# Attention steps in another order: values first, then the keys or the queries of two tiles in one projection

## The chip, the cores and the metric

The kernel runs on one core of a Trainium2 chip. The metric is the device time of one launch in microseconds (us). An execution that was profiled is also shown; its trace has a start and a duration for the instructions of every engine: PE (TensorE, matrix products), PEld (TensorE's weight loads), DVE (VectorE), ACT (ScalarE), POOL (GpSimd) and SP (SyncE, which here only starts transfers).

## The reference, cut to what matters

64 sequences of 64 tokens with 256 features pass through a cross attention that gives cosines, a self attention with 16 heads of 16 features, and a mixture of 14 experts of which each token takes one. All numbers are float32. The change lies in the self attention:

```python
x = x + cosines(_layernorm(x), ctx_768, ...)
# self attention, h = 16 heads, hd = 16; x below is _layernorm(x)
q, k, v = proj(wq, bq), proj(wk, bk), proj(wv, bv)
attn = softmax(einsum('bhqd,bhkd->bhqk', q, k) / sqrt(hd))
o = einsum('bhqk,bhkd->bhqd', attn, v)
align = sum(o * v, -1) / (sum(v * v, -1) + EPS)
o = o - align * v                      # the part of o along v is taken away
x = x + einsum('bsd,ed->bse', o, wo) + bo
# experts: logits = _layernorm(x) @ router_w, argmax, softmax, two layers with gelu
x = x + moe(_layernorm(x), ...)
```

## The kernel before

The 4096 tokens are 32 tiles of 128 (two sequences each). Three stages follow each other: the context stage (`context_step`, 16 pairs of tiles), the attention stage (`attention_step`, 32 tiles) and the expert stage (39 or more slots of 128 tokens). Each engine has a program of its own that is written out by hand; it does its instructions strictly in that order, and semaphores (`need(engine, semaphore, value)`) are all that ties the engines together. So the order of the calls in each `attention_step` is the schedule.

The attention stage is a software pipeline. Step i works on several tiles at once: on tile i its projections, on tile u = i-1 its scores, on v = i-2 the turned probabilities and the product with the values, on y = i-3 the normalised output and its part along v, on w = i-4 the output projection Wo, the residual sum and the router's logits. k is i modulo the unrolling, p is the tile's place in double buffers. What PE does in one step of before, in this order:

1. the keys of tile i (`project_tile(wk_s, 0)`, L1454), from xnT, the turned normalised tile;
2. Wo of tile w (`project`, L1418) into PSUM bank 6, from oT, ACT's copy of the turned output;
3. the queries of tile i (`project_tile(wq_s, 1)`, L1454);
4. the probabilities of tile v turned (`turn_probabilities`, L1378) into banks 2 and 3, from which ACT copies them (L1126);
5. the values of tile i with the router's first part (L1483), into bank 6 as well;
6. the next tile's normalised rows turned (`turn`, L1277 on xn), for ACT to copy into xnT (L1187);
7. the scores of tile u (L1431), 16 matmuls of 64 rows;
8. in every fourth step (k modulo 4 is 3) the ranks of a group of four tiles (`rank_group`, L1391 to L1395), from DVE's onehot;
9. probabilities times values of tile v (`weigh_values`, L1410) into bank 7;
10. the output of tile y turned (`turn_output`, L1277 on o_f).

DVE in one step of before: 1/sum and o_n of tile y (L787, L790), the next tile normalised (L783), the residual sum `rec` of tile w, which needs Wo (L807), logits (L809), statistics (L813), `dot` and `coef` (L823, L832), the row sums of the squared values (vvsum, L874), o_f (L884), which waits for POOL's `along` (L560), then the values and the router's first part read out of bank 6 (v_s L888, l1 L892), and at last the scores: their maximum (L897) and the subtraction (L908), which marks them `centred`. Every fourth step has the small instructions of a group between them (`gather` for k modulo 4 equal to 3, `settle` for 0, `late` for 1). In the late steps of POOL's loop (tiles 12 to 27) `along` also waits for the group's shares (`settled`, L555), which DVE makes at L871 between coef and o_f.

ACT in one step: kT and qT out of bank 4 with their biases (L1161, L1167), the turned probabilities, the keys spread by head (L1176, four times), xnT, the values spread (L1148 to L1153), oT (L1136), the exponentials (L1140).

Two waits matter to the change. Values and Wo share bank 6: PE's Wo waits for l1_ok, PE's values for logit_ok, so DVE must have read the one before the other is written. And weigh_values of a settle step waits for `ranked` (L843), since the ranks lie in bank 7 too.

## Time and profile before

| what | value |
|---|---|
| median of 3 runs | 514.36 us (514.04 to 520.12) |
| the profiled execution | 510.49 us, of which 508.3 are the span from its first to its last instruction |
| granted TensorE clock | 0.999 of full |
| PE busy | 488.8 us, 96% of the span |
| DVE busy | 334.3 us, 66% |
| ACT busy | 332.1 us, 65% |
| POOL busy | 244.9 us, 48% |
| DMA | 69.77 MB, mean 137 GB/s |

The busy shares are means over three stages. The context stage fills about the first 100 us, the attention stage the time from there to about 345 us, and the expert stage the rest. A PE that shows as busy is not for that reason PE at its peak, since the ends of matmuls are modelled; the time of a group is better read as the distance from its start to the start of the next one.

### The profile page before, as it was taken

The page shows a single profiled execution, that of the slowest core. Times are in us where ns is not written, and L with a number is a line of the kernel's source. Part 1 is how long each engine was busy: PE and PEld are TensorE (multiplying, and loading weights), DVE is VectorE, ACT ScalarE, POOL GpSimd, SP SyncE. Part 2 cuts the span into 40 slices and gives each one's busy share as a digit, 9 for nine tenths or more (in the row PEclk, how much of TensorE's full clock was granted, in tenths as well). Part 3 has the DMA queues.
Part 4 walks back from the last instruction along what each step waited for, and adds up shares of the span by engine and source line. Part 5 has one row for each costly group of instructions (what it writes and reads, how often), then busy time and mean ns, then how long its engine had stood idle before and what let it go on. Part 6 is the DMA issues. An engine that isn't in the chain of part 4 may idle for free.

```text
span 508.3 us, 14245 instructions
## 1 busy us (share of the span) xinstructions
PE 488.8 (96%) x4316; PEld 389.4 (77%) x4317; DVE 334.3 (66%) x1024; ACT 332.1 (65%) x809; POOL 244.9 (48%) x430
## 2 busy tenths in 40 slices
PE   8999999999999999999999999999879999999995
PEld 6544444567888888888888888778768999999994
DVE  4576665667889899888889989987443233332332
ACT  3765656589889988988888898775343433434331
POOL 2578665355334654655665465543553333233233
PEclk9999999999999999999999999999999999999999
DMA  8969994500001232123222212163655666665630
GB/s 298 312 196 274 314 300 147 169 2 2 2 1 49 76 94 93 56 85 94 73 67 78 62 38 59 65 214 111 208 181 188 201 224 202 206 228 180 213 97 30
DMA packets 35346, 69.77 MB, mean 137 GB/s; under 512 B 6672, under 2 KB 22034, under 8 KB 35296
## 3 DMA queue, kind: packets, MB, share of 16 engines
q1 hardware_dynamic: 31456, 60.06, 39.0%
q0 software_dynamic: 3408, 8.85, 4.6%
q8 instruction: 23, 0.38, 0.3%
q10 hardware_dynamic: 432, 0.26, 0.2%
q14 instruction: 27, 0.22, 0.1%
HBM read 58.27 MB, written 11.48 MB: 137 GB/s over the span
## 4 chain that ended last, share of the span: by engine, by line
PE 63%; DVE 5%; issue 4%; ACT 3%; POOL 2%; another core or an unknown queue 2%; DVEq 0%; POOLq 0%; ACTq 0%
PE psum L1527 11%; PE psum L1540 11%; PE psum L1454 8%; PE psum L1418 6%; PE psum L1431 6%; PE psum L1410 6%; PE psum L1277 5%; PE psum L1378 5%; PE psum L1483 5%; DVE arena L908 1%; POOL out L608 1%; POOL tok L522 1%; ACT oT L1136 0%; ACT arena L1140 0%
## 5 line engine op out<-in xcount | busy, mean ns | idle before, releaser
L1527 PEld LDWEIGHTS psum<-arena,ring 128*128 128x128 f32 x624 | 75.2, 192 | 7.5 <-ACT arena L1210 5.2
L1527 PE MATMUL psum<-arena,ring 128*128 128x128 f32 x624 | 76.3, 275 | 4.7 <-ACT arena L1210 4.7
L1540 PE MATMUL psum<-w_s,arena 128*128 x312 | 74.1, 381 | 0.0
L1210 ACT ACTIVATE arena<-psum 128x256 f32<-128x256 f32 x39 | 15.0, 384 | 90.2 <-PE psum L1277 46.0
L1026 DVE TENSOR_TENSOR arena<-psum,tok 128x256 f32<-128x256 f32 x39 | 16.6, 425 | 86.2 <-PE psum L1540 80.0
L550 POOL TENSOR_TENSOR ov<-o_n,v_s 128x256 f32<-128x256 f32 x32 | 26.1, 815 | 77.4 <-DVE o_n L790 77.4
L1540 PEld LDWEIGHTS psum<-w_s,arena 128*128 128x128 f32 x312 | 56.4, 190 | 6.3
L1176 ACT ACTIVATE arena<-kT,head_mask 128x256 f32<-128x256 f32 x128 | 59.3, 531 | 0.0
L608 POOL DMA_INDIRECT out<-arena,token_of x39 | 38.8, 996 | 18.8 <-POOL token_of L600 14.1
L1216 ACT ACTIVATE arena<-psum,b_s 128x128 f32<-128x128 f32 x156 | 44.3, 374 | 4.0 <-PE psum L1527 2.2
L897 DVE TENSOR_REDUCE smax<-psum 128x16 f32<-128x1024 f32 x32 | 39.1, 1223 | 11.5 <-PE psum L1431 11.4
L1140 ACT ACTIVATE arena<-arena 128x1024 f32<-128x1024 f32 x32 | 33.8, 1056 | 15.9 <-DVE arena L908 15.8
L600 POOL TENSOR_TENSOR token_of<-slot_rec,zero_u 128x1 uint32<-128x1 uint32 x39 | 9.4, 241 | 66.3 <-DVE arena L1031 66.1
L546 POOL DMA_INDIRECT routed<-rec,pos x32 | 34.5, 1079 | 11.3 <-issue 6.0
L1410 PEld LDWEIGHTS psum<-arena 128*64 128x64 f32 x1024 | 32.4, 138 | 9.5 <-issue 8.3
L908 DVE TENSOR_TENSOR arena<-psum,smax 128x1024 f32<-128x1024 f32 x32 | 37.9, 1184 | 0.0
L1418 PE MATMUL psum<-wo_s,oT 128*128 128x270 f32 x128 | 36.1, 404 | 1.7 <-ACT oT L1136 1.3
L1410 PE MATMUL psum<-arena 128*64 128x34 f32 x1024 | 36.1, 225 | 0.3 <-ACT arena L1126 0.3
L1431 PE MATMUL psum<-arena,qT 64*64 64x256 f32 x512 | 35.0, 389 | 1.1 <-DVE arena L908 1.1
L1454 PE MATMUL psum<-xnT,wk_s 128*128 128x128 f32 x256 | 34.9, 277 | 1.0 <-issue 0.8
L1454 PEld LDWEIGHTS psum<-xnT,wq_s 128*128 128x128 f32 x256 | 33.2, 191 | 2.2
L1483 PE MATMUL psum<-av_s,xnT 128*128 128x270 f32 x128 | 34.6, 392 | 0.2 <-issue 0.2
(206 smaller groups left out, 1073.4 us busy)
## 6 DMA issues: line engine op xcount, KB each, us to landing
ring<-w SPq DMA_DIRECT2D x39, 512.0 KB
w_s<-ctxT SPq DMA_DIRECT2D x15, 768.0 KB, 8.8
w_s<-w SPq DMA_DIRECT2D x16, 448.0 KB, 3.4
slot_rec<-routed SPq DMA_DIRECT2D x39, 132.0 KB
tok<-x SPq DMA_DIRECT2D x16, 256.0 KB, 8.3
w_s<-xT SPq DMA_DIRECT2D x12, 256.0 KB, 6.2
routed<-pad_rec SPq DMA_DIRECT2D x1, 1980.0 KB, 8.8
tok<-b SPq DMA_DIRECT2D x14, 128.0 KB
```

Source lines behind the costliest of these rows:

```text
L608: pool.indirect_dma_start(out=out, out_offset=bass.IndirectOffsetOnAxis(ap=token_of[:, q, :], axis=0), in_=yout[:, q, :], in_offset=None, ...
L897: dve.tensor_reduce(smax[:, :], s_ps, AX.X, ALU.max).then_inc(s["smax_ok"], 1)
L908: dve.tensor_tensor(prob[:, (k - 1) % 2, :].rearrange("p (h j) -> p h j", h=NH), s_ps, smax[:, :].unsqueeze(2).broadcast_to([P, NH, S]), A ...
L1176: last = act.activation(kd[:, p, :, :, g * S:(g + 1) * S], kT[:, p, :].rearrange("p (c b j) -> p c b j", c=KC, b=2), ACT.Copy, scale=head_ ...
L1216: last = act.activation(hidT[:, p, f * P:(f + 1) * P], hid_bank(p)[:, f * P:(f + 1) * P], ACT.Gelu, bias=b1_s[:, bass.ds(e * FC + f, 1)])
L1410: mm = pe.matmul(bank(7)[h, n * VW:(n + 1) * VW], probT[:, p, n * P + b * S:n * P + (b + 1) * S], vd[:, p, b, n, :], start=True, stop=True)
L1418: mm = pe.matmul(bank(6, DX), oT[:, q, d * P:(d + 1) * P], wo_s[:, d, :], start=d == 0, stop=d == KC - 1)
L1431: mm = pe.matmul(bank(g)[h, c * HG * S:(c + 1) * HG * S], qT[r, q, c * P + b * S:c * P + (b + 1) * S], kd[r, q, c, b, :], start=True, stop ...
L1454: mm = pe.matmul(bank(4)[:, at:at + P], weight[:, d, c * P:(c + 1) * P], xnT[:, p, d * P:(d + 1) * P], start=d == 0, stop=d == KC - 1)
L1483: mm = pe.matmul(bank(6, DX), xnT[:, p, d * P:(d + 1) * P], av_s[:, d, :], start=d == 0, stop=d == KC - 1)
L1527: mm = pe.matmul(hid_bank(p)[:, f * P:(f + 1) * P], w1_s[:, r, c * F + f * P:c * F + (f + 1) * P], xgT[:, p, c * P:(c + 1) * P], start=c = ...
L1540: mm = pe.matmul(bank(2 + q, D), hidT[:, q, f * P:(f + 1) * P], w2_s[:, bass.ds(e * (FC * D) + f * D, D)], start=f == 0, stop=f == FC - 1)
```

## The change

Tiles go through the projections in pairs. The normalised rows of two tiles are turned together at odd steps (`turn_pair`, four transposes into bank 5) and copied by ACT in one instruction. The keys of both tiles are projected in the even step (`project_pair(wk_s, ...)`, matmuls of 256 columns in place of 128), the queries of both in the odd step. xnT, qT and kT change their layout for that, and DVE normalises two tiles ahead. In PE's step the values come first, then the pair projection, Wo, the turned probabilities, at odd steps the pair of xn, the scores, and the rest as before. ACT copies the turned probabilities in two halves, the first as soon as four of the eight are there. DVE reads the values and l1 at the head of its step in place of its end, and vvsum ahead of `rec` in place of behind coef; l1 has eight places in place of four. Wo waits for the values of its own step (l1_ok of i + 1) in place of the step before.

```diff
 DVE, attention_step
+                def values():
+                    need(dve, s["val_psum"], i + 1)
+                    need(dve, s["along_ok"], i - 3)
+                    dve.tensor_tensor(v_s[:, k % 4, :], bank(6, D), bv_s[:, :], ALU.add).then_inc(s["val_ok"], 1)
+                    dve.scalar_tensor_tensor(l1[:, k % RING, :], bank(6)[:, D:DX], std[:, bass.ds(i, 1)], lbias[:, :],
+                                             ALU.mult, ALU.add).then_inc(s["l1_ok"], 1)
...
 PE
+            def turn_pair():
+                for c in range(KC):
+                    for j in range(2):
+                        at = (2 * c + j) * P
+                        mm = pe.transpose(bank(5)[:, at:at + P], xn[:, j, c * P:(c + 1) * P], ident[:, :])
+                mm.then_inc(s["xT_psum"], 2)
...
-                def project_tile(weight, m):
+                def project_pair(weight, signal):
                     for c in range(KC):
-                        at = (m * KC + c) * P
                         for d in range(KC):
-                            mm = pe.matmul(bank(4)[:, at:at + P], weight[:, d, c * P:(c + 1) * P],
-                                           xnT[:, p, d * P:(d + 1) * P], start=d == 0, stop=d == KC - 1)
-                    return mm
+                            mm = pe.matmul(bank(4)[:, c * 2 * P:(c + 1) * 2 * P], weight[:, d, c * P:(c + 1) * P],
+                                           xnT[:, m, d, :, :].rearrange("p j n -> p (j n)"), start=d == 0, stop=d == KC - 1)
+                    mm.then_inc(signal, 2)
...
+                if live(i) and not opening:
+                    values()
+                if live(i) and p == 0:
                     need(pe, s["q_ok"], i)
+                    project_pair(wk_s, s["k_psum"])
+                if live(i) and p == 1:
+                    need(pe, s["k_ok"], i + 1)
+                    project_pair(wq_s, s["q_psum"])
...
                 if live(w):
-                    need(pe, s["l1_ok"], i)
+                    need(pe, s["l1_ok"], i + 1)
                     project(w, p)
...
+                if live(t) and p == 1:
+                    need(pe, s["xn_ok"], i + 3)
                     need(pe, s["oT_ok"], w + 1)
+                    need(pe, s["q_ok"], i + 1)
+                    turn_pair()
 ACT
             def copy_probabilities(v, p):
+                need(act, s["o_psum"], v - 1)
+                need(act, s["pT_half"], v + 1)
+                act.activation(probT[:, p, 0:512], bank(2), ACT.Copy)
                 need(act, s["pT_psum"], v + 1)
-                act.activation(probT[:, p, :], psum[:, 1024:2048], ACT.Copy).then_inc(s["pT_ok"], 1)
+                act.activation(probT[:, p, 512:1024], bank(3), ACT.Copy).then_inc(s["pT_ok"], 1)
```

On PE, in the loop over steps 8 to 27, from one Wo to the next in a step of before (sizes are outputs; wo_s, wk_s, wq_s and av_s are the weights of output, keys, queries and values):

```order
L1418 MATMUL psum<-wo_s,oT 128x270 x2
L1454 MATMUL psum<-xnT,wq_s 128x128 x4
L1378 MATMUL psum<-ident,arena 128x128 x8
L1483 MATMUL psum<-av_s,xnT 128x270 x2
L67 REGISTER_ALU
L1277 MATMUL psum<-ident,xn 128x128 x2
L1431 MATMUL psum<-arena,qT 64x256 x8
L1410 MATMUL psum<-arena 64x34 x16
L1277 MATMUL psum<-ident,o_f 128x128 x2
L1454 MATMUL psum<-xnT,wk_s 128x128 x4
```

The same stretch now, from the Wo of an even step to that of the odd step behind it:

```order
L1433 MATMUL psum<-wo_s,oT 128x270 x2
L1384 MATMUL psum<-ident,arena 128x128 x8
L1446 MATMUL psum<-arena,qT 64x256 x8
L1425 MATMUL psum<-arena 64x34 x16
L1283 MATMUL psum<-ident,o_f 128x128 x2
L1483 MATMUL psum<-av_s,xnT 128x270 x2
L1466 MATMUL psum<-xnT,wq_s 128x256 x4
```

Between the turned output (o_f) and the next Wo there stood the keys of one tile; now the values and a projection of two tiles stand there.

On DVE, a plain step of before from the residual sum on (the scores' maximum is smax; the subtraction writes the arena):

```order
L807 TENSOR_TENSOR rec<-psum,tok 128x256
L809 TENSOR_TENSOR logit<-psum,l 128x14
L813 BN_STATS stats<-rec 128x6
L823 TENSOR_REDUCE dot<-ov 128x16
L832 TENSOR_TENSOR coef<-dot,rvv 128x16
L874 TENSOR_REDUCE vvsum<-vv 128x16
L880 BN_AGGR rec<-stats 128x2
L884 TENSOR_TENSOR o_f<-o_n,along 128x256
L888 TENSOR_TENSOR v_s<-psum,bv_s 128x256
L892 SCALAR_TENSOR_TENSOR l<-psum,std,lbias 128x14
L897 TENSOR_REDUCE smax<-psum 128x16
```

The same stretch now, with the head of the step ahead of it:

```order
L788 TENSOR_TENSOR v_s<-psum,bv_s 128x256
L789 SCALAR_TENSOR_TENSOR arena<-psum,std,lbias 128x14
L796 RECIPROCAL rsum<-psum 128x16
L801 TENSOR_TENSOR o_n<-psum,rsum 128x256
L783 TENSOR_SCALAR xn<-tok,mean,rstd 128x256
L812 TENSOR_REDUCE vvsum<-vv 128x16
L819 TENSOR_TENSOR rec<-psum,tok 128x256
L821 TENSOR_TENSOR logit<-psum,arena 128x14
L825 BN_STATS stats<-rec 128x6
L835 TENSOR_REDUCE dot<-ov 128x16
L844 TENSOR_TENSOR coef<-dot,rvv 128x16
L889 BN_AGGR rec<-stats 128x2
```

v_s, l1 (now in the arena) and vvsum have moved ahead of the residual sum; between coef and o_f only the last statistics are left.

## Rows read from the trace of the kernel before

**Rows 1.** Windows: busy us and (count) per engine, 25 attention steps.

```profile
128.26:312.39 184.13, 183.28 (x2134) 154.67 (x2132) 163.71 (x482) 162.63 (x408) 99.61 (x138) 1.00 0.20 63
```

**Rows 2.** The same window, the scores' line alone (PE, PEld).

```profile
128.26:312.39 184.13, 27.36 (x400) 12.84 (x400) 1.00 0.20 63
```

**Rows 3.** PE's timeline: start us, busy us, engine, line.

```profile
246.81 1.18 PE L1418 MATMUL psum<-wo_s,oT 128*128 128x270 f32 x4
...
265.40 1.09 PE L1431 MATMUL psum<-arena,qT 64*64 64x256 f32 x16
266.43 1.13 PE L1410 MATMUL psum<-arena 128*64 128x34 f32 x32
267.48 0.44 PE L1277 MATMUL psum<-ident,o_f 128*128 128x128 f32 x2
267.76 1.06 PE L1454 MATMUL psum<-xnT,wk_s 128*128 128x128 f32 x8
268.66 1.15 PE L1418 MATMUL psum<-wo_s,oT 128*128 128x270 f32 x4
269.65 1.05 PE L1454 MATMUL psum<-xnT,wq_s 128*128 128x128 f32 x8
270.54 1.04 PE L1378 MATMUL psum<-ident,arena 128*128 128x128 f32 x8
271.41 1.08 PE L1483 MATMUL psum<-av_s,xnT 128*128 128x270 f32 x4
272.33 0.38 PE L1277 MATMUL psum<-ident,xn 128*128 128x128 f32 x2
272.64 1.09 PE L1431 MATMUL psum<-arena,qT 64*64 64x256 f32 x16
273.66 0.20 PE L1391 MATMUL psum<-onehot,before 128*128 128x56 bf16 x1
273.88 1.13 PE L1410 MATMUL psum<-arena 128*64 128x34 f32 x32
```

**Rows 4.** PE's timeline in the context stage: matmuls of 256 columns.

```profile
99.66 1.03 PE L1319 MATMUL psum<-w_s,arena 128*128 128x256 f32 x4
```

**Rows 5.** DVE's timeline: settle and late steps, then a plain step, then gather.

```profile
248.26 0.42 DVE L807 TENSOR_TENSOR rec<-psum,tok 128x256 f32<-128x256 f32 x1 [0.62 <-PE psum L1418]
...
249.94 0.21 DVE L843 TENSOR_TENSOR ranked<-psum,onehot 128x56 f32<-128x56 f32 x1
...
255.48 0.42 DVE L807 TENSOR_TENSOR rec<-psum,tok 128x256 f32<-128x256 f32 x1
...
258.64 0.43 DVE L884 TENSOR_TENSOR o_f<-o_n,along 128x256 f32<-128x256 f32 x1 [0.38 <-POOL along L560]
...
262.79 0.42 DVE L807 TENSOR_TENSOR rec<-psum,tok 128x256 f32<-128x256 f32 x1
...
265.16 0.42 DVE L884 TENSOR_TENSOR o_f<-o_n,along 128x256 f32<-128x256 f32 x1 [0.39 <-POOL along L560]
...
265.83 0.22 DVE L892 SCALAR_TENSOR_TENSOR l<-psum,std,lbias 128x14 f32<-128x14 f32 x1
266.65 1.23 DVE L897 TENSOR_REDUCE smax<-psum 128x16 f32<-128x1024 f32 x1 [0.59 <-PE psum L1431]
...
269.05 0.25 DVE L787 RECIPROCAL rsum<-psum 128x16 f32<-128x16 f32 x1
...
270.09 0.42 DVE L807 TENSOR_TENSOR rec<-psum,tok 128x256 f32<-128x256 f32 x1
...
271.99 0.21 DVE L868 TENSOR_REDUCE arg<-cand 128x4 f32<-128x56 f32 x1
```

**Rows 6.** ACT's timeline in the plain step.

```profile
263.70 0.62 ACT L1161 ACTIVATE kT<-psum,bk_s 128x128 f32<-128x128 f32 x2
...
264.72 1.04 ACT L1126 ACTIVATE arena<-psum 128x1024 f32<-128x1024 f32 x1
...
268.13 0.38 ACT L1136 ACTIVATE oT<-psum 128x256 f32<-128x256 f32 x1
```

141 lines of the change are left out of this document (69 added, 72 removed).

## The prediction

> **What bounds the kernel now.** I read the busy shares by stage first, then PE's timeline of one attention step, then DVE's timeline of the same steps for who waits there. In the window with 25 attention steps (the scores' line has 16 records a step, and 400 there [rows 2]) PE is busy for 183.28 of 184.13 us, DVE for 163.71, ACT for 162.63 [rows 1]. So a step takes 184.13 / 25 = 7.365 us, PE bounds it, and DVE has only 0.82 us of it left. In the timeline the groups follow each other without a gap [rows 3]; from weigh_values to the end of the next scores (266.43 to 273.66) are 7.23 us. With the ranks (273.66 to 273.88, 0.22, every fourth step) that makes 7.29, so only some 0.08 us a step are small waits.
>
> The second thing to see is DVE's order. It waits 0.39 us for `along` before o_f and 0.59 us for the scores [rows 5]; its residual sum never stands still in the plain step, because Wo comes early in PE's step and turns up while DVE still has other work.
>
> **What PE gains.** Two projections of 128 columns take 0.89 us each (269.65 to 270.54), 8 records with 1.05 busy [rows 3]; 4 records of 256 columns show 1.03 [rows 4]. Time goes with columns: a pair costs about 2 x 0.89 less 2 x 0.02 = 1.74 us. That is 0.04 us a step. The transposes of xn cost the same in fours (0.87 / 8 = 0.109 each, 0.44) as in twos, but for the change to 64-row matmuls behind them: two take 0.31 with it (272.33 to 272.64), so 0.09 is that change, and the even steps pay it behind the probabilities. Wo, which takes 0.99 where it is held a little (268.66 to 269.65), comes down to the 0.92 of the values (271.41 to 272.33).
>
> The Trainium skill, page "TensorE: Matmul & The Clock Gate", section "Back-to-back issue gap", says that in a sustained stream of weight loads and matmuls one matmul of 128 columns takes about 81 ns and one of 512 about 131, which puts 256 columns near 98 (an estimate from that page). By it a pair would take 8 x 0.098 = 0.78 us in place of 1.74; the rows, where four records of 256 columns are as long as eight of 128, don't agree.
>
> So PE's own floor is, for an even step, Wo 0.92, probabilities 0.87, change 0.09, scores 1.03, weigh 1.05, o_f 0.28, values 0.92, pair 1.74: 6.90 us. An odd step has 0.44 more: 7.34. The mean is 7.12, with ranks 7.175, against 7.365: 0.19 a step, 4.7 us over 25 steps, if nothing else comes to bind.
>
> **What the new order ties together.** Ahead of Wo there now stand the turned output, the values and a pair: T to W' = 0.28 + 0.92 + 1.74 = 2.94 us, where T is the start of turn_output and W that of Wo. Before, only 0.28 + 0.90 lay there. Wo's result lets DVE go on with the residual sum, and coef and o_f stand behind that sum in DVE's order; and o_f is what turn_output waits for. That closes a ring: Wo, residual sum, o_f, turn_output, values, pair, next Wo. Its parts:
>
> - Wo to the sum: the scores' maximum starts 1.25 us after the first score, whose group is 1.03 long, so 0.22 behind the group [rows 3, 5]; Wo's group of 0.92 gives 1.14. The other end is the 1.45 of the settle step (246.81 to 248.26), where Wo had waited for oT. I take 1.14, since Wo will not wait there.
> - The sum to o_f: 2.37 in a plain step (262.79 to 265.16). Taking vvsum out from between saves nothing, since DVE was waiting for `along` there. In a late step of POOL's loop it is 3.16 (255.48 to 258.64). o_f itself takes 0.42.
>
> The ring is 1.14 + 2.37 + 0.42 + 2.94 = 6.87 us in a plain step, about PE's even step; in a late step it is 7.66. Before, with 1.18 in place of 2.94, it was 1.76 shorter and never bound.
>
> Two more waits ride on the residual sum. The ranks need onehot: 1.90 from the sum to arg (270.09 to 271.99), then 0.21 each for arg and onehot, 2.32 in all; so they start 3.46 us after Wo, where PE gets to them after 3.35. And weigh_values of a settle step needs `ranked`, 1.68 + 0.21 = 1.89 after the sum (248.26 to 249.94): 3.03 after Wo, where PE comes at 2.91. Both were covered before by the values and queries that stood ahead of them.
>
> DVE has a chain of its own. Let E be the moment when the subtraction ends. o_f to smax is 0.34 (half of the 0.67 for o_f and v_s), smax to E 2.40 (266.65 to 269.05). Then come v_s and l1 (0.33 + 0.22), rsum to the sum (1.04) and vvsum (0.33): the sum starts no sooner than E + 1.92, and Wo not before E + 0.55, as it waits for l1.
>
> **One round of four steps in the loop**, with W = 0 at the settle step:
>
> - settle: sum 1.14; weigh waits until 3.03, T = 3.03 + 1.05 = 4.08; W' = 7.02; E' = 1.14 + 2.37 + 0.34 + 2.40 = 6.25.
> - late: sum at 8.17 (DVE's chain, 0.01 behind Wo's); T = 8.17 + 3.16 + 0.42 = 11.75 (PE alone 11.42); W' = 14.69; E' = 14.07.
> - plain: sum 15.99 (DVE's chain); T = 15.99 + 2.79 = 18.78 (PE alone 18.65); W' = 21.72; E' = 21.10.
> - gather: sum 23.02 (DVE's chain); ranks 25.34; T = 25.34 + 0.22 + 1.05 = 26.61; W' = 29.55.
>
> So 29.55 us for four steps, 7.39 a step, as before: the ring, the group waits and DVE's chain take what PE gains. I count four such rounds (steps 11 to 26), 118.2. Steps 3 to 6 have no group and take two even and two odd steps, 28.48. Steps 7 to 10 have a group but no wait of `along` for the shares: 7.80 + 7.02 + 7.34 + 6.90 = 29.06. One more gather makes 7.83. The sum is 183.6 against 184.13: -0.6 us.
>
> **ACT** makes four copies of 128 columns in 1.02 us (263.70 to 264.72) [rows 6] for each tile's keys and queries, 2.04 for two tiles; four copies of 256 columns cost 4 x 0.38 by the oT copy, 1.52. The probabilities in two halves add between nothing and one start (0.38 less 0.26), the double xnT copy costs no more than two. That is between -0.5 and 0 us for two tiles. I take it at nothing, hidden by ACT's idle 21.5 us in the window [rows 1]; if that cover went, the turned probabilities would wait for the exponentials. The second half goes on from when the last transposes end, and PE has 1.03 us of scores between them and weigh_values, against some half of 1.04 for the copy: hidden.
>
> **Ends of the stage.** The first queries are now projected a step later, so their copy has no cover once; at the other end DVE's plan of the slots stands on the same chain in both kernels. No row shows either. The bounds are -1 us (one projection less in the first step) and +1.7 us (one pair uncovered); I take +0.5, nearer to the pair. Context and expert stage are untouched: 0. POOL and SP have the same instructions; `vv` there starts earlier, as the values come earlier.
>
> The sum is -0.1 us: 510.49 becomes 510.4 for the profiled execution, which is 3.87 us under the median; for the median that is 514.3, say 514.
>
> **Rivals.**
>
> 1. *PE's floor holds.* DVE's waits overlap better than my rounds say, and steps come down to 7.175: -4.7 + 0.5, so 510.2, down to 509 if the first steps gain too. For it: DVE has 0.82 us idle a step, and my margins are a tenth of a us. Against: the ring and DVE's chain both come out at 7 us or more.
> 2. *Wo's result is late (the slower side).* If the sum starts 1.45 us after Wo, as in the settle step of before, the round becomes 7.33 + 7.97 + 7.18 + 7.98 = 30.46. Over the 25 steps that is 4.6 us more than before, with 0.5 about 519.5. It decides from about 1.2 us on, where the ring passes PE's own time in the plain steps too. Against: the 1.45 has a waiting Wo in it.
> 3. *Width costs nothing.* If records cost as much at 256 columns as at 128, a pair takes 0.89, T to W' is 2.09 and DVE's own chain sets the step: 1.92 + 2.37 + 0.34 + 2.40 = 7.03, in late steps 7.82. That gives 28.9 a round, 4 us less over the stage: 510.3. This is the way of the page named above; the rows speak against it.
> 4. *The change does not do what it says.* Pairs stream no faster than singles (1.78) and hidden copies are hidden as before: 0.04 x 25 = 1 us more, 515.
>
> **How the numbers follow.** Forecast 0.53, floor 0.19, late result 0.17, no gain in pairs 0.08, width 0.03. The range is 509 to 520: it leaves out about half of the floor case below and half of the late case above, some 0.17. A change of 2%, 10 us, is about what a measurement of this kernel can tell from no change. To be faster by that, steps would have to lose 0.4 us, twice PE's gain: 0.04. To be slower by that, the late result would have to double its price: 0.07. Within 2%: 0.89.
>
> **What would show it.** In the changed kernel: pairs with 1.74 us from start to start; PE idle ahead of turn_output in late and plain steps, ahead of the ranks and of weigh_values after them; DVE's sum waiting for Wo or starting right behind vvsum; Wo no longer waiting for oT; rounds of about 29.5 us. I am wrong if PE has no such idle time (rival 1), if the sum starts 1.3 us or more behind Wo (rival 2), or if the time is lost where ACT's exponentials or copies release PE.

## The result and the profile after

The changed kernel takes 520.13 us (median of 10 runs, 515.11 to 521.97), the kernel before beside it 513.41 (10 runs). The ratio is 1.0118, with an interval of 1.0081 to 1.0156: the change makes the kernel 6 to 7 us slower, just past the end of my range (520.0). The profiled execution took 516.45 us, 5.96 more than the one of before, at a mean granted clock of 0.994.

The windows of the changed kernel, first over the stretch of [rows 1], then two behind the hand-over to the experts (length, then busy us and count of PE, PEld, DVE, ACT and POOL, granted clock, DMA share, GB/s):

```profile
128.26:312.39 184.13, 178.11 (x1910) 144.07 (x1911) 163.95 (x471) 159.92 (x364) 97.72 (x135) 1.00 0.19 62
...
384.00:388.00 4.00, 2.67 (x15) 2.67 (x16) 1.42 (x5) 1.52 (x5) 1.66 (x3) 0.74 0.61 198
388.00:392.00 4.00, 4.00 (x24) 3.73 (x24) 0.85 (x3) 1.42 (x5) 1.03 (x2) 0.84 0.54 170
```

PE is busy for 5.2 us less in the same stretch than in [rows 1]: it waits now, and has stopped being the bound. In the last two rows the mean granted clock is 0.74 and 0.84 of full, so for a part of them it was at its lower level, 1.2 in place of 2.4 GHz.

PE's timeline, from weigh_values of a settle step over the late step to the next three Wo, answers to [rows 3]:

```profile
254.28 1.13 PE L1425 MATMUL psum<-arena 128*64 128x34 f32 x32 [0.32 <-DVE ranked L855]
...
258.25 1.07 PE L1433 MATMUL psum<-wo_s,oT 128*128 128x270 f32 x4
259.17 1.06 PE L1384 MATMUL psum<-ident,arena 128*128 128x128 f32 x8
...
261.61 1.13 PE L1425 MATMUL psum<-arena 128*64 128x34 f32 x32
263.23 0.41 PE L1283 MATMUL psum<-ident,o_f 128*128 128x128 f32 x2 [0.49 <-DVE o_f L893]
263.47 1.08 PE L1483 MATMUL psum<-av_s,xnT 128*128 128x270 f32 x4
264.39 1.89 PE L1466 MATMUL psum<-xnT,wk_s 128*128 128x256 f32 x8
266.11 1.07 PE L1433 MATMUL psum<-wo_s,oT 128*128 128x270 f32 x4
...
273.17 1.07 PE L1433 MATMUL psum<-wo_s,oT 128*128 128x270 f32 x4
...
276.98 0.19 PE L1406 MATMUL psum<-onehot,before 128*128 128x56 bf16 x1 [0.39 <-DVE onehot L886]
...
281.15 1.07 PE L1433 MATMUL psum<-wo_s,oT 128*128 128x270 f32 x4
```

Read it by starts. The pair takes 1.72 us (264.39 to 266.11), Wo 0.92 (258.25 to 259.17). PE stands still ahead of weigh_values for `ranked`, of turn_output for o_f and of the ranks for onehot. From Wo to Wo it is 7.86 us in the late step, then 7.06 in the plain and 7.98 in the gather step.

DVE's timeline of the late and the plain step answers to [rows 5]:

```profile
259.48 0.42 DVE L819 TENSOR_TENSOR rec<-psum,tok 128x256 f32<-128x256 f32 x1 [0.18 <-PE psum L1433]
...
261.69 0.18 DVE L883 RECIPROCAL rec<-lsum 128x4 f32<-128x4 f32 x1
...
262.66 0.43 DVE L893 TENSOR_TENSOR o_f<-o_n,along 128x256 f32<-128x256 f32 x1 [0.72 <-POOL along L560]
263.00 1.22 DVE L899 TENSOR_REDUCE smax<-psum 128x16 f32<-128x1024 f32 x1
...
265.39 0.41 DVE L788 TENSOR_TENSOR v_s<-psum,bv_s 128x256 f32<-128x256 f32 x1
...
267.34 0.42 DVE L819 TENSOR_TENSOR rec<-psum,tok 128x256 f32<-128x256 f32 x1
...
269.71 0.43 DVE L893 TENSOR_TENSOR o_f<-o_n,along 128x256 f32<-128x256 f32 x1 [0.73 <-POOL along L560]
270.06 1.22 DVE L899 TENSOR_REDUCE smax<-psum 128x16 f32<-128x1024 f32 x1
```

In these steps smax no longer waits for the scores, as it did for 0.59 us in [rows 5]. What is left on DVE are waits for Wo and for `along`.

The start of smax in each tile is the best ruler: it stands once a step, in every kernel. Between the two profiled executions smax of tile 0 moves by 2.07 us (113.77 to 115.84; 0.50 of it comes from the context stage, whose last sum moves from 113.12 to 113.62), of tile 2 by 1.34, of tile 27 by 3.55 and of tile 31 by 6.11. So of the 6.1 us the context has 0.5, the start 0.8, the loop 2.2 (184.02 us from tile 2 to tile 27 become 186.23) and the last four steps 2.6 (31.28 become 33.84).

The tail in PE's timeline of the changed kernel:

```profile
328.43 1.18 PE L1433 MATMUL psum<-wo_s,oT 128*128 128x270 f32 x4 [2.32 <-DVE arena L789]
...
336.66 1.18 PE L1433 MATMUL psum<-wo_s,oT 128*128 128x270 f32 x4 [1.09 <-DVE arena L789]
...
343.60 1.09 PE L1446 MATMUL psum<-arena,qT 64*64 64x256 f32 x16 [1.45 <-ACT arena L1182]
```

and the same two Wo in the kernel before:

```profile
321.54 1.15 PE L1418 MATMUL psum<-wo_s,oT 128*128 128x270 f32 x4 [0.31 <-ACT oT L1136]
...
329.94 1.15 PE L1418 MATMUL psum<-wo_s,oT 128*128 128x270 f32 x4 [0.29 <-ACT oT L1136]
```

L789 makes l1. DVE does the plan of the head slots ahead of it, as its timeline in the changed kernel shows:

```profile
324.01 1.19 DVE L910 TENSOR_TENSOR arena<-psum,smax 128x1024 f32<-128x1024 f32 x1
325.11 0.38 DVE L948 CAST plan_i<-counts 45x14 int32<-45x14 f32 x1
...
327.81 0.42 DVE L788 TENSOR_TENSOR v_s<-psum,bv_s 128x256 f32<-128x256 f32 x1
328.15 0.22 DVE L789 SCALAR_TENSOR_TENSOR arena<-psum,std,lbias 128x14 f32<-128x14 f32 x1
```

The plan stands for 2.70 us between the subtraction and v_s (325.11 to 327.81), and Wo of the new order needs the l1 of its own step. In the kernel before Wo needed only that of the step ahead, and waited 0.31 us, for oT.

One thing no single profile shows. The twelve runs that list their clock fall apart: six have a mean granted clock of 0.993 to 0.996 and take 515.1 to 517.6 us, six have 0.985 to 0.987 and take 519.5 to 522.0. Of 109 runs of the kernel before, taken beside the experiments, one is below 0.988. None of the 6.1 us above is the clock: in the changed kernel's profile it first falls at 386 us, behind the attention stage.

### The profile page after: what moved, and what is told of

Same layout as the page of the kernel before. It is cut to its first block, busy times and chain, and to the rows that moved or that the text cites. A ratio compares the mean times of both kernels' runs of the same rounds, so it can differ in the third digit from the quotient of the medians.

```text
span 514.6 us, 13651 instructions
## 1 busy us (share of the span) xinstructions
PE 486.0 (94%) x4060; PEld 379.3 (74%) x4061; DVE 338.1 (66%) x1024; ACT 331.1 (64%) x761; POOL 245.4 (48%) x430
## 4 chain that ended last, share of the span: by engine, by line
PE 36%; DVE 24%; issue 10%; POOL 5%; ACT 3%; another core or an unknown queue 2%; DVEq 1%; POOLq 0%; ACTq 0%
PE psum L1550 12%; PE psum L1563 11%; DVE smax L899 5%; PE psum L1466 3%; DVE arena L910 3%; PE psum L1433 2%; PE psum L1283 2%; PE psum L1425 2%; DVE rec L819 2%; POOL along L560 2%; PE psum L1483 2%; DVE v_s L788 1%; DVE dot L835 1%; DVE stats L825 1%
## 5 line engine op out<-in xcount | busy, mean ns | idle before, releaser
L1550 PEld LDWEIGHTS psum<-arena,ring 128*128 128x128 f32 x624 | 76.4, 194 | 5.9 <-ACT arena L1216 3.6
L1550 PE MATMUL psum<-arena,ring 128*128 128x128 f32 x624 | 77.6, 278 | 3.1 <-ACT arena L1216 3.1
L1182 ACT ACTIVATE arena<-kT,head_mask 128x256 f32<-128x256 f32 x128 | 58.0, 500 | 1.2
L1433 PE MATMUL psum<-wo_s,oT 128*128 128x270 f32 x128 | 34.8, 394 | 3.8 <-DVE arena L789 3.4
L560 POOL TENSOR_TENSOR along<-v_s,coef 128x256 f32<-128x256 f32 x32 | 19.9, 623 | 37.6 <-DVE coef L844 30.6
L522 POOL TENSOR_TENSOR tok<-tok,arena 128x512 f32<-128x512 f32 x16 | 20.6, 1285 | 28.9 <-DVE arena L751 28.8
```

The source lines that it names most:

```text
L1182: last = act.activation(kd[:, p, :, :, g * S:(g + 1) * S], kT[:, :, p, :].rearrange("p c (b j) -> p c b j", b=2), ACT.Copy, scale=head_mas ...
L1433: mm = pe.matmul(bank(6, DX), oT[:, q, d * P:(d + 1) * P], wo_s[:, d, :], start=d == 0, stop=d == KC - 1)
L1550: mm = pe.matmul(hid_bank(p)[:, f * P:(f + 1) * P], w1_s[:, r, c * F + f * P:c * F + (f + 1) * P], xgT[:, p, c * P:(c + 1) * P], start=c = ...
```

## The experiments

Seventeen runs, one of them of the kernel before again. The ratio of a row is to runs of the kernel before taken beside it. The last four columns come from the starts of smax: that of tile 0, the time from tile 2 to 27 (25 steps), one round of four in the loop (tile 19 to 23), and the tail (27 to 31).

| kernel | median us | ratio to before | tile 0 | 25 steps | round | tail |
|---|---|---|---|---|---|---|
| before (first profile) | 513.41 | | 113.77 | 184.02 | 29.50 | 31.28 |
| changed | 520.13 | 1.008 to 1.016 | 115.84 | 186.23 | 30.03 | 33.84 |
| before_again | 514.47 | 0.999 to 1.005 | 113.62 | 184.09 | 29.56 | 31.29 |
| pairs_old_order | 518.67 | 1.008 to 1.015 | 117.31 | 187.62 | 30.06 | 31.66 |
| order_single | 521.32 | 1.013 to 1.019 | 115.11 | 189.87 | 30.69 | 33.57 |
| whole_copy | 521.64 | 1.012 to 1.019 | 116.44 | 187.00 | 30.06 | 36.13 |
| split_old_order | 517.23 | 1.005 to 1.010 | 118.20 | 186.13 | 29.90 | 33.68 |
| split_new_order | 522.11 | 1.014 to 1.024 | 117.65 | 187.87 | 29.96 | 35.64 |
| along_first | 522.16 | 1.010 to 1.022 | 117.39 | 187.13 | 30.00 | 34.92 |
| plan_spread | 521.85 | 1.012 to 1.023 | 117.28 | 186.19 | 30.03 | 34.41 |
| split_old_scalar | 510.41 | 0.994 to 1.001 | 115.57 | 182.12 | 29.24 | 31.07 |
| old_order_mended | 511.52 | 0.997 to 1.002 | 115.08 | 182.26 | 29.09 | 31.81 |
| squares_late | 522.16 | 1.014 to 1.023 | 115.73 | 188.05 | 30.27 | 33.54 |
| tail_mended | 518.40 | 1.007 to 1.013 | 116.47 | 186.24 | 30.03 | 33.69 |
| scalar_old_order | 523.51 | 1.010 to 1.021 | 120.32 | 187.21 | 30.03 | 34.29 |
| pairs_scalar | 516.77 | 1.004 to 1.009 | 116.75 | 185.57 | 29.87 | 32.78 |
| old_order_ends | 511.71 | 0.994 to 1.001 | 115.67 | 182.38 | 29.33 | 29.64 |
| along_idle | 519.39 | 1.003 to 1.011 | 115.26 | 183.82 | 29.42 | 34.80 |
| along_plan | 516.88 | 1.004 to 1.010 | 119.10 | 183.81 | 29.41 | 34.49 |

Tile 0 lies between 113.6 and 120.3 us, and the end of the context stage, which no edit touches, alone wanders by 5.1 us between traces: there DVE waits for the standard deviations to come back by DMA (between 60 and 119 us it waits 0.7 us in the changed kernel's trace, 4.9 in along_first's, 9.0 in scalar_old_order's). So I read the causes from the last three columns.

**Order or pairs?** pairs_old_order undoes the order of PE and DVE in the changed kernel (ACT keeps its new one). In short, on PE values() goes back behind the turned probabilities, on DVE values() ahead of smax and vvsum behind onehot.

```diff
-  PE: values(); project_pair(); project(w, p); turn_probabilities(v, p)
+  PE: project_pair(); project(w, p); turn_probabilities(v, p); values()
```

> The changed kernel with its pairs and its two half copies, but values (and v_s, l1 and the sum of squares on VectorE) back in the places they have in the kernel before. Theory 1, the new order costs: with values first every step runs on one ring through VectorE and GpSimd (centring, l1, Wo, residual sum, coefficients, along, o_f, row maximum), which fewer TensorE columns do not shorten. Put back, TensorE's own work sets the pace again, 7.18 us a step with ranks instead of 7.365: steps 3 to 27 take 179 to 181 us instead of 184.1, the late queries at the start keep some +1.5, and the time is 509 to 512 us, ratio 0.992 to 0.998. Theory 2, the pairs cost (late queries, two tiles at once in ScalarE and VectorE): the loop stays at 30.0 us a round of four and the time near 518 to 520. Theory 3, VectorE's own chain sets the pace in any order: rounds of 29.5 to 30.0, 514 to 519 us.

order_single gives the kernel before the order alone, with tiles projected singly:

```diff
-  PE: keys; project(w, p); queries; turn_probabilities(v, p); values()
+  PE: values(); keys; queries; project(w, p); turn_probabilities(v, p)
```

> The kernel before with the new order alone: values first in the step (v_s, l1 and the sum of squares early on VectorE, l1 kept for eight tiles), then keys and queries of one tile as in the kernel before, Wo, turned probabilities, scores; no pairs, one whole copy of the probabilities. Theory 1 (the order costs): rounds of four at least as long as the changed kernel's 30.0 us and the same late tail, the start as in the kernel before: 517 to 521 us, ratio 1.007 to 1.015. Theory 2 (the pairs cost): 512 to 515 us, like the kernel before. Theory 3 (VectorE's chain in any order): 514 to 518.

Each alone is as slow as both: rounds of 30.06 and 30.69 us. So neither the order alone (theory 1) nor the pairs alone (theory 2) is what costs. The tail does tell them apart: 33.57 us with the order alone, as in the changed kernel, and 31.66 with the pairs alone, near the 31.28 of the kernel before. So the tail's loss comes with the order. Theory 3, DVE's chain in any order, falls with split_old_scalar below, which keeps DVE's old order and has rounds of 29.24. In order_single o_f waits 0.72 us for `along` and turn_output 0.72 us for o_f, as in the changed kernel (0.72 and 0.49). In pairs_old_order PE has no such wait; there the residual sum waits for Wo (11.7 us in 21 waits from 130 to 318), and the probabilities for the exponential (3.6 us in 12):

```profile
258.43 1.89 PE L1463 MATMUL psum<-xnT,wq_s 128*128 128x256 f32 x8
260.16 1.07 PE L1430 MATMUL psum<-wo_s,oT 128*128 128x270 f32 x4
261.66 1.06 PE L1381 MATMUL psum<-ident,arena 128*128 128x128 f32 x8 [0.42 <-ACT arena L1141]
```

The pair stands whole between turn_output and Wo, 1.73 us where the kernel before has 0.90.

**The halves, and the clock.** whole_copy takes the two half copies back into one:

```diff
-                need(act, s["pT_half"], v + 1)
-                act.activation(probT[:, p, 0:512], bank(2), ACT.Copy)
                 need(act, s["pT_psum"], v + 1)
-                act.activation(probT[:, p, 512:1024], bank(3), ACT.Copy).then_inc(s["pT_ok"], 1)
+                act.activation(probT[:, p, :], psum[:, 1024:2048], ACT.Copy).then_inc(s["pT_ok"], 1)
```

> The changed kernel with the turned probabilities copied in one instruction instead of two halves. If ScalarE is off the path that sets the end: no change from the changed kernel, 518 to 521 us, rounds of four 29.9 to 30.1. If the earlier first half covers a wait of TensorE's weighing (it would start some 0.3 us later in each of 32 steps): 523 to 530.

before_again is the kernel before, unchanged:

> The kernel before, unchanged, to see the granted clock and span of each run. If part of the 6.7 us is a clock lowered in the hand-over to the experts, the runs of this kernel keep 0.99 or more and 511 to 515 us, while half of the changed kernel's runs show 0.985 and 520 to 522. If the clock has nothing to do with the change, this kernel's runs show 0.985 about as often, and then 516 to 518 us.

The halves are worth 0.03 us in the round of the table and 0.8 in the 25 steps: little. The median of 521.64 goes with the clock: three of four runs have 0.984 or 0.985. The kernel before keeps 0.988 to 0.994 in its twelve runs and takes 512.9 to 518.0 us in them; its spread goes with the clock as well, with 516.6 to 518.0 us in the three runs at 0.988 to 0.990 and at most 515.5 in the others. whole_copy's trace shows where the clock goes. Behind the same pause of 2.32 us as in the changed kernel, in PE's timeline:

```profile
329.89 2.17 PE L1429 MATMUL psum<-wo_s,oT 128*128 128x270 f32 x4 [2.32 <-DVE arena L789]
331.85 1.63 PE L1382 MATMUL psum<-ident,arena 128*128 128x128 f32 x8
333.41 1.09 PE L1442 MATMUL psum<-arena,qT 64*64 64x256 f32 x16
```

Wo takes 2.17 us where the changed kernel's profile has 1.18: from 330 to 332 us the granted clock is 0.50 here, 1.2 GHz, and 1.00 there. While the kernel computes, there are four such stretches in this trace (from about 330, 347, 377 and 391 us) and one in the changed kernel's (from 386), all beside pauses of PE in the tail or the hand-over.

**Wo's place, and ACT's order.** split_old_order is pairs_old_order with Wo between the two output halves of the pair; split_new_order does the same to the changed kernel:

```diff
-                    project_pair(wk_s, s["k_psum"])      # whole, ahead of Wo
+                    project_pair(*pair, 0)               # first output half
                 if live(w):
                     project(w, p)
+                if live(i):
+                    project_pair(*pair, 1)
```

> The run with pairs in the old order again, with one thing changed: the pair projection is cut in two, its first output half ahead of Wo and its second half behind it, as keys and queries stood around Wo in the kernel before. Theory 4 (Wo's place): what both earlier runs share is that 1.73 us of keys or queries stand between the turned output and Wo instead of 0.89, so Wo's result reaches the residual sum some 0.85 us later, and the ring Wo, sum, coefficients, along, o_f, row maximum, centring, exponential, probabilities, Wo, which goes round in two steps, becomes longer than TensorE's own work. Then this kernel's rounds of four shrink from 30.06 to 28.8 to 29.3 us, steps 3 to 27 take 180 to 183 us, and with the late start (+3.5) kept the time is 511 to 515 us. Rival (two tiles at once are dear wherever Wo stands, by the late queries, ScalarE's larger copies or the turn of two tiles): rounds stay at 29.8 to 30.1 and the time at 517 to 520.

> The changed kernel with its pair projection cut in two, Wo between the halves. Theory 4 (Wo's place): Wo can start up to 0.87 us earlier, but it still waits for l1 of its own step, 0.55 us behind the centring, so that rounds of four go from 30.03 to 29.2 to 29.7 us: 515 to 518 us. Rival (VectorE's chain behind the values, not Wo, sets the pace): rounds stay within 0.15 of 30.03, and the time within 1 us of the changed kernel's 520.

Both came out as their rivals had it: rounds of 29.90 and 29.96. But in split_old_order the sum hardly waits for Wo any more (2.2 us in 6 waits, against 11.7), so something else had come forward. ACT's timeline there: the exponential stands right behind the second half of the spread keys (L1179) and starts at 268.10, while DVE's subtraction, which it needs, ended by 267.49, when DVE's next instruction began.

```profile
266.88 0.38 ACT L1137 ACTIVATE oT<-psum 128x256 f32<-128x256 f32 x1
267.29 0.91 ACT L1179 ACTIVATE arena<-kT,head_mask 128x256 f32<-128x256 f32 x2
268.10 1.04 ACT L1141 ACTIVATE arena<-arena 128x1024 f32<-128x1024 f32 x1
```

That order of ACT came with the change. split_old_scalar puts it back; scalar_old_order does so in the changed kernel alone; pairs_scalar has it with the whole pair ahead of Wo:

```diff
-  ACT: turned pair; first values; keys 0, 1; second values; output; keys 2, 3; exponentiate
+  ACT: keys 0, 1; turned pair; keys 2, 3; first values; output; exponentiate; second values
```

> The run with the split pair in the old order, and ScalarE's work too in the order of the kernel before (keys spread, turned tiles, keys spread, first values, output, exponential, second values); the pairs and the half copies stay. Theory 5: there the exponential stood behind the second half of the spread keys and started 0.4 to 0.6 us after the centring was done, the probabilities 0.1 to 0.2 us after TensorE was free for them, and the turned output's copy came 0.1 to 0.25 us late for Wo. With the order back, TensorE is held by its own work again: rounds of four 28.8 to 29.3 us instead of 29.90, steps 3 to 27 at 179.5 to 182, and 511.5 to 515 us with the late start and its tail. Rival: TensorE's own instructions take 29.9 us a round with pairs, its waits being only modelled: rounds 29.7 to 30.0, 516 to 518.

> The pairs in the old order with ScalarE's old order too, but the pair whole ahead of Wo (the run split_old_scalar has Wo between its halves: rounds of 29.1 to 29.4 us, 510.4 us). If Wo's place costs by itself: the residual sum waits 0.4 to 0.8 us for Wo, rounds 29.5 to 29.9, 512.5 to 515.5 us. If ScalarE's order was the whole of it: rounds 29.1 to 29.4, 510 to 511.5.

> The changed kernel with ScalarE's work alone in the order of the kernel before. If ScalarE's order is what the changed kernel's loop loses (the exponential behind the second half of the spread keys): rounds of four 29.2 to 29.6 us instead of 30.03, 515 to 518 us. If the ring of the new order through l1, Wo, the residual sum, along and the row maximum sets the pace: rounds 29.9 to 30.4, since the first values now come later, 519 to 522 us.

In the old order the rounds form a square. Whole pair: 30.06 with the new ACT order, 29.87 with the old. Split pair: 29.90 and 29.24. Over 25 steps it is 187.62 and 185.57, 186.13 and 182.12: ACT's order alone gives back 2.05 us, Wo's place alone 1.49, both together 5.50, more than the sum. Each hides a part of what the other is worth. pairs_scalar's 516.77 us lie above the range expected for either outcome. With both mended smax goes in PE's own steps for most of a round:

```profile
259.76 1.23 DVE L896 TENSOR_REDUCE smax<-psum 128x16 f32<-128x1024 f32 x1
...
266.66 1.23 DVE L896 TENSOR_REDUCE smax<-psum 128x16 f32<-128x1024 f32 x1 [0.29 <-PE psum L1443]
...
274.00 1.22 DVE L896 TENSOR_REDUCE smax<-psum 128x16 f32<-128x1024 f32 x1 [0.31 <-PE psum L1443]
```

6.90 and 7.34 us, the floors of the prediction for even and odd steps. One step in each group of four still takes 7.4 to 7.9. In the changed kernel ACT's order is innocent: scalar_old_order's round is 30.03 as well, and its 25 steps take 187.21 us.

**What sets the changed kernel's round.** squares_late moves vvsum back between coef and o_f. along_first and along_idle move POOL's waits for the record of a group behind `along`; since those waits then needed another instruction to stand on, along_first moves the squares of the values (vv) ahead of the scatter, and along_idle adds one number instead.

```diff
-                if not isinstance(x, int):
-                    settled(x, (k - 9) % RING)
                 if live(y):
                     need(pool, s["coef_ok"], y + 1)
...
+                if not isinstance(x, int):
+                    settled(x, (k - 9) % RING)
+                    pool.tensor_tensor(idle[:, :], eps[0:1, :], eps[0:1, :], ALU.add)
```

> The changed kernel with VectorE's sum of squares (0.35 us) back between coefficients and o_f, as in the kernel before, where it lies in the wait for along. If the step runs on the ring through Wo (l1 at 0.55 us behind the centring, Wo 1.2, coefficients 1.4, along 0.7, o_f, row maximum and centring 2.7): the residual sum only waits longer for Wo, rounds 29.7 to 30.0 instead of 30.03, 519 to 521 us. If VectorE's own chain sets the pace: 0.3 to 0.35 us less in each step, rounds 28.7 to 28.9, 511 to 513.

> The changed kernel with GpSimd's waits for the record of a group moved behind along and the squares of the values (steps 12 to 27, where the waits stand ahead of along). In a late step along now need not wait for VectorE's reciprocal of the probabilities. If that wait is what makes the late step 7.9 instead of 7.0 us: the four late steps of the loop shrink by 0.5 to 0.7 us each, rounds of four 29.4 to 29.5, 517 to 518.5 us. If the late step is long by VectorE's five instructions for the routes or by Wo's result: under 0.2 a step, 519 to 520.5.

> The changed kernel with GpSimd's waits for the record of a group behind along, now on an addition of one number between along and the scatter, the squares staying behind the scatter, so that they no longer fall together with o_f. If the late step is long by that wait: 7.3 instead of 7.9 us, the other three as in the changed kernel, rounds of four 29.3 to 29.5 us, 516.5 to 518.5. If the gain of the late step is given back by the ring in the next steps, collision or not: rounds 29.9 to 30.1, 519.5 to 522.

squares_late: the sum only waits longer for Wo (14.0 us in 25 waits from 130 to 318 us, against 6.2 in 9 in the changed kernel), and the round, which was to shrink a little, grows to 30.27. So the ring through Wo sets the pace, not DVE's busy time.

along_first: late steps of 7.30 instead of 7.94 us, as expected, but the plain step took 7.37 instead of 7.06, and the round stayed. The expectation had not seen that vv would fall together with o_f. DVE's row, then POOL's:

```profile
271.34 0.82 DVE L893 TENSOR_TENSOR o_f<-o_n,along 128x256 f32<-128x256 f32 x1 [0.64 <-POOL along L558]
```

```profile
271.26 0.61 POOL L577 TENSOR_TENSOR vv<-v_s 128x256 f32<-128x256 f32 x1
```

along_idle keeps vv behind the scatter. POOL's timeline, then DVE's, in its late step:

```profile
259.33 0.62 POOL L559 TENSOR_TENSOR along<-v_s,coef 128x256 f32<-128x256 f32 x1 [0.96 <-DVE coef L846]
```

```profile
257.70 0.42 DVE L821 TENSOR_TENSOR rec<-psum,tok 128x256 f32<-128x256 f32 x1 [0.27 <-PE psum L1435]
...
260.36 0.39 DVE L895 TENSOR_TENSOR o_f<-o_n,along 128x256 f32<-128x256 f32 x1
```

`along` is released by coef. In the changed kernel the reciprocal (L883) releases it, as its POOL timeline has it:

```profile
262.00 0.62 POOL L560 TENSOR_TENSOR along<-v_s,coef 128x256 f32<-128x256 f32 x1 [1.77 <-DVE rec L883]
```

From the sum to o_f it is 2.66 us instead of 3.18, the late step takes 7.48 instead of 7.94, and the round 29.42. The 25 steps take 183.8 us, less than before's 184.0. So the loop's loss against the kernel before is what the late step costs: POOL waits for DVE's probabilities ahead of `along`, which the ring waits for. The time itself gained too little to tell it from the changed kernel's ratio (1.003 to 1.011).

The clash of vv and o_f also stands in the changed kernel itself, at the start of the stage: there five o_f (of 127.66, 135.51, 142.76, 150.08 and 165.20 us) take 0.81 or 0.82, each with vv beginning 0.07 to 0.09 ahead of it. In DVE's timeline, then POOL's:

```profile
135.51 0.82 DVE L893 TENSOR_TENSOR o_f<-o_n,along 128x256 f32<-128x256 f32 x1 [0.64 <-POOL along L560]
```

```profile
135.44 0.61 POOL L579 TENSOR_TENSOR vv<-v_s 128x256 f32<-128x256 f32 x1
```

order_single has the same five; pairs_old_order and the kernel before have none (at most 0.44). So it comes with the order. What it costs was not tested; by 0.4 us each, four of them within the 25 steps, it is an estimate of up to 1.6 us.

**The tail.** plan_spread cuts the plan into five pieces on DVE ahead of the residual sum and of o_f of tiles 29 to 31; tail_mended does it with fewer pieces in the late step, and puts Wo ahead of the last scores; along_plan adds to along_idle the plan and the tables behind l1 instead of ahead of the values. The edits of the three, in this order:

```diff
-            attention_step(HEADT + 5, 5, aside=(("counts", head_counts),))
-            head_plan()
-            attention_step(HEADT + 6, 6)
-            head_tables()
-            attention_step(HEADT + 7, 7)
+            attention_step(HEADT + 5, 5, aside=(("counts", head_counts), ("residual", head_slots), ("output", head_sums)))
+            attention_step(HEADT + 6, 6, aside=(("residual", head_passed), ("output", head_experts)))
+            attention_step(HEADT + 7, 7, aside=(("residual", head_tables),))
```

```diff
+            attention_step(HEADT + 5, 5, aside=(("counts", head_counts), ("residual", head_slots)))
+            attention_step(HEADT + 6, 6, aside=(("residual", head_sums), ("output", head_passed)))
+            attention_step(HEADT + 7, 7, aside=(("residual", head_experts), ("output", head_tables)))
...
-                    before_scores()
-                    all_scores()
                     need(pe, s["l1_ok"], i)
                     project(w, p)
+                    before_scores()
+                    all_scores()
```

```diff
-            head_plan()
-            attention_step(HEADT + 6, 6)
-            head_tables()
-            attention_step(HEADT + 7, 7)
+            attention_step(HEADT + 6, 6, aside=(("valued", head_plan),))      # behind values()
+            attention_step(HEADT + 7, 7, aside=(("valued", head_tables),))
```

> The changed kernel with the plan of the head slots cut into five pieces that stand on VectorE ahead of the residual sum and of o_f of tiles 29 to 31, where it waits for TensorE and GpSimd, instead of ahead of the values of steps 30 and 31. If the late tail (9.55 and 8.36 us between row maxima instead of 8.47 and 7.87 before) comes of the plan standing ahead of v_s and l1, for which Wo now waits (2.32 and 1.09 us of TensorE): these waits go, the two steps take 8.3 and 7.8, and the time falls by 1.2 to 2.5 us to 517.5 to 519. If VectorE is simply full there: under 0.6 us.

> The changed kernel with its tail alone mended: the plan of the head slots in five pieces that stand in VectorE's waits of tiles 29 to 31, and Wo of the last step ahead of the scores of the last tile, which wait 1.45 us for spread keys. If TensorE's pauses in the tail (2.32, 1.09 and 1.45 us) cost twice, by themselves and by a clock at half speed in the stretch behind them (in the runs with a mean clock of 0.985): the low stretches at 328 to 352 us go, most runs show 0.99 or more, and the time is 515.5 to 518. If the low clock comes by chance or from the hand-over to the experts behind 376 us alone: half the runs stay at 0.985 to 0.987, and the time gains the 1 to 1.5 us of the plan alone, 518.5 to 520.

> The run along_idle with the plan of the head slots, and then its tables, moved on VectorE from ahead of the values of steps 30 and 31 to right behind v_s and l1, so that Wo no longer waits for them (2.3 and 0.4 us of TensorE in along_idle's trace). If TensorE's pause is what the tail costs, by itself and by the half clock behind it (0.69 to 0.88 at 324 to 332 us): the step of 10.54 us falls to 8.4 to 8.8, no low stretch before 340 us, and the median falls by 1.5 to 3 us to 516.5 to 518. If VectorE is full there, the plan only shifts the pause from Wo to the turned output behind it: the step stays at 9.2 us or more, and the median within 1 us of 519.4.

plan_spread missed: the first pieces made the late step 9.52 us (8.09 in the changed kernel), the next two took 7.21 and 7.96 (9.55 and 8.36), and the last 9.72 with a stretch at half clock from 343 us on. tail_mended's trace shows low stretches from 333 us on, and 7 of its 12 runs have a clock of 0.981 to 0.986, the profiled one the lowest: mending the tail this way did not bring the clock back. In along_plan the two steps fall from along_idle's 10.54 and 8.32 to 8.90 and 7.78, Wo waits no more, and the low stretch at 325 us is gone. Against the changed kernel, which ran them at full clock (9.55 and 8.36), that is 1.2 us. But pauses come back behind it, as the second half of the expectation said:

```profile
332.67 0.41 PE L1285 MATMUL psum<-ident,o_f 128*128 128x128 f32 x2 [1.83 <-DVE o_f L897]
...
340.05 0.19 PE L1408 MATMUL psum<-onehot,before 128*128 128x56 bf16 x1 [1.53 <-DVE onehot L890]
...
343.20 1.99 PE L1448 MATMUL psum<-arena,qT 64*64 64x256 f32 x16 [1.45 <-ACT arena L1184]
```

The last row is at half clock again. Its ratio is along_idle's. So the plan ahead of l1 is shown as a price of the two steps, 1.2 of the tail's 2.6 us; along_plan's tail as a whole is no shorter (34.49), since the last step takes 9.73, in part at half clock. That the tail's pauses make half of the runs slow is not shown, since no kernel took them all away.

**Versions that could beat both.** old_order_mended is split_old_scalar with all edits of the ends and along_first's on POOL; old_order_ends has two of those of the ends:

```diff
+                if isinstance(t, int) and t == 2:
+                    normalise(3, 1)                      # DVE: tile 3 one step earlier
+                if isinstance(i, int) and i == 1:
+                    need(pe, s["q_ok"], i + 1)
+                    all_scores()                         # PE: ahead of turn_pair()
-                    before_scores(); all_scores(); project(w, p)     # PE, last step
+                    project(w, p); before_scores(); all_scores()
```

> The kernel of the first run of this group, with the start and the tail mended: tile 3 is normalised one step earlier and the first scores stand ahead of the second turn of two tiles; the plan of the head slots in five pieces in VectorE's waits of tiles 29 to 31; along ahead of the waits for the records on GpSimd; Wo ahead of the scores of the last tile. If the start costs the late turn and the tail the plan: 1 to 1.5 us less at the start and 1 to 2.5 less in the tail than the first run of the group, 508.5 to 512, below the kernel before's 513. Rival: both ends are set by what the pair needs anyway (queries of two tiles) and by VectorE being full: within 1 us of the first run.

> The run split_old_scalar with two of the four edits of its ends: the start (tile 3 normalised earlier, first scores ahead of the turn of two tiles; 0.15 us there) and Wo ahead of the scores of the last tile (the last step took 6.61 instead of 7.48 us). The plan of the head slots stays in one piece, since its five pieces cost 0.7 us more in the tail. If these gains are kept: 509 to 510.3 us, ratio to the kernel before 0.993 to 0.998. If the experts' start takes them back: 510 to 511.5, no difference.

The two edits of the start together bring 0.76 us: smax of tile 1 starts 7.10 us behind the last sum of the context stage in both, 7.86 in split_old_scalar. Wo first in the last step saves 1.4 in old_order_ends (6.04 instead of 7.48 from tile 30 to 31). In old_order_mended the steps with the plan in pieces take 1.6 longer (25.20 instead of 23.59 from tile 27 to 30), more than I had put into the expectation. None of it shows in the ratios. The three versions in the old order lie at 0.998, 1.000 and 0.997 of the kernel before, each interval with 1 in it, where the changed kernel lies at 1.012: they win back what the change lost, and none is shown to be faster than the kernel before.

## Why the prediction was wrong

Two terms of the sum failed, by about the same size: the ends of the stage (+0.5 us taken, +3.4 measured in the profiled executions) and the loop (-0.6 taken, +2.2 measured). A third, the clock, was put at nothing and came to some 3 us of the medians.

- **The ends of the stage: a wrong step.** I took +0.5 us with +1.7 as the bound, and wrote that DVE's plan of the slots stands on the same chain in both kernels. The start cost 0.8 in the profile, within that bound, but the tail 2.6. The sentence overlooked its own rule four paragraphs up, that Wo waits for l1: with it the plan stands between smax and Wo. order_single and pairs_old_order show that the tail's loss comes with the order; along_plan shows 1.2 us of it as the plan's. Another 0.65 lies in the late step at tile 28 (8.09 us, 7.44 before); the rest was not taken apart.
- **The loop: the right ring, sized too short.** Predicted from Wo to Wo for the late, plain, gather and settle step: 7.67, 7.03, 7.83 and 7.02, sum 29.55. Measured from 258.25 on: 7.86, 7.06, 7.98 and 7.08, sum 29.98. The late step has 1.23 from Wo to the sum (1.14 taken), 3.18 to o_f (3.16), 0.57 from o_f to turn_output (0.42) and 2.88 to Wo (2.94). The ranks start 3.81 us after Wo (3.62). These are small terms, nearly all the same way, 1.6 us over the four rounds; steps 3 to 10 were 1.1 us longer than I had them, where the sum had no term for vv beside o_f. Together that makes +2.2 instead of -0.6.
- **The price of `along` in the late step** was in the sum, taken over from [rows 5] as it stood (3.16). along_idle shows that 0.5 of it is POOL waiting for the shares ahead of `along`. In the kernel before it lay off the path; on a ring such a wait had to be looked at for itself.
- **PE's floor** was right: pair 1.72 us (1.74 taken), Wo 0.92, even and odd steps 6.90 and 7.34. That PE would lose it to waits was forecast, and it did, in the changed kernel and in pairs_old_order. DVE's chain was right too: 1.95 from the subtraction's end, where v_s starts, to the sum (265.39 to 267.34; 1.92 taken).
- **ACT at nothing** holds for the changed kernel (scalar_old_order, whole_copy), not for the pairs: in the old order ACT's new order costs 0.19 us a round with the pair whole and 0.66 with it split.
- **The clock** had no term. [rows 1] showed 1.00, and nothing in the trace of before could size it; but a forecast that takes away PE's lead over its waits could have had it as a rival. It is worth 4.1 us between the two groups of the changed kernel's runs (medians 521.1 and 517.0). With all runs in the upper group the medians would differ by some 3.6 in place of 6.7 us, and the result would lie inside my range: that it lies outside hangs on the clock, while the terms above were wrong without it.
- **The rivals.** Rival 2 gave 519.5, near the result, but not by its mechanism: the sum starts 1.23 us after Wo, not 1.45. Rivals 1, 3 and 4 are out: PE waits, and a pair takes 1.72 us, neither 0.89 nor 1.78.

Left open: which pauses take the clock, and why six of twelve runs only. A long pause by itself is not enough: the kernel before has one of 3.10 us at 379.6 us, in the hand-over, and its clock stays at 1.00 from 376 to 388. With pairs in the new order about six in ten of some 70 runs are below 0.988, with pairs in the old order 7 of 66, with single tiles in the new order none of 6, though order_single's trace has the pause ahead of Wo too (2.38 us). So the low clock comes with pairs and new order together; how is not shown.

## What to carry to other kernels

When work is moved so that a wait closes a ring over two engines and a third (here Wo, sum, `along`, o_f, turn_output), list every instruction that stands on the ring in every kind of step, the rare ones at the ends too, and every wait that another engine carries in front of its part. When one of two changes is undone and little is gained, undo them in a square before calling either harmless: Wo's place and ACT's order gave 1.49 and 2.05 us alone, and 5.50 together. And where a bound engine is made to pause, look at its granted clock in several runs, not in one profile.

## What the runs showed of the hardware

- VectorE and GpSimd in each other's way: o_f took 0.82 us when GpSimd's multiplication of the same width (vv) began 0.08 us ahead of it, 0.38 to 0.44 elsewhere; an instruction of four columns (posf) took 0.48 instead of 0.16 beside `along`. The Trainium skill, page "GPSIMD Engine Reference", section "1. Specifications", says that GpSimd shares its interfaces to the state buffer with VectorE, and that they contend with VectorE's instructions that have two inputs there, as o_f has. The trace agrees with its 0.82 us.
- The granted clock can fall behind a pause of 2.3 us, and it need not: the same pause was followed by Wo in 2.17 us at a granted clock of 0.50 in one trace and in 1.18 at 1.00 in another.
- The same program's context stage ended up to 5.1 us later from trace to trace, going with the wait for the standard deviations, which are written to memory in transfers of 1 KB and read back in transfers of 128 KB.
